# Attention heads: the row sums of the three-tile chunk are issued two steps later, and three sums of norms one step later

### What does this kernel compute?

```python
x = x + _layernorm(_L0_attn_ref(_layernorm(x), Wq, bq, Wk, bk, Wv, bv, Wo, bo))
x = x + _layernorm(_L0_ffn_ref(_layernorm(x), weight, w_scale, bias))
# attention, per head:
q, k, v = x @ Wq + bq, x @ Wk + bk, x @ Wv + bv
probs = softmax(q @ k.T * D ** -0.5 + causal)
y = probs @ v            # then all heads: y @ Wo + bo
# linear layer:
scale = max(|x|) / 127;  q = round(x / scale);  out = (q @ weight.T) * scale * w_scale + bias
```

### Which lines change?

A chunk with fewer than six key tiles gets its row sums two steps later. In the first plan that is the first chunk of each head: from step 5 to step 7. Its split stays in step 10 and its combining in step 14, because these were already set by the combining before. In the second plan no chunk is that short. Beside it a sum of norms isn't put on the fourth step behind a combining, if the next one of its kind leaves room. In the first plan the combinings stand in steps 6, 14, 19, 24, 37 and 54 of a head, and three sums of norms move by one step: that of the first queries from 10 to 11, one of keys from 28 to 29 and one of queries from 41 to 42.

```diff
+        self.late = [2 if len(ks) < 6 else 0 for ks in self.keys]
         self.split_at, self.comb_at = [], []
         last = LAG + 6
         for c in range(self.NC):
             end = self.first[c + 1] - 1
-            self.split_at.append(max(end + LAG + 1, last + 1))
+            self.split_at.append(max(end + LAG + 1 + self.late[c], last + 1))
             self.comb_at.append(max(self.split_at[-1] + 3, last + 5))
             last = self.comb_at[-1]
         taken = {(x + d) % self.N for x in self.comb_at for d in (-2, -1, 0, 1, 2, 3)}
+        near = {(x + 4) % self.N for x in self.comb_at}
         self.bound_at = {}
         for j in sorted(self.bounds):
             at = self.done[j] + 3
-            while at % self.N in taken:
+            limit = min(d for i, (kind, _) in enumerate(jobs) if kind == jobs[j][0]
+                        for d in (self.done[i], self.done[i] + self.N) if d > self.done[j])
+            while at % self.N in taken or (at % self.N in near and at + 1 < limit):
                 at += 1
...
+    def sums_due(self, g):
+
+        for late in (2, 0):
+            u = g - LAG - late
+            if 0 <= u < H * self.N and self.ends[u % self.N] and \
+                    self.late[self.steps[u % self.N][0]] == late:
+                return u
+        return None
...
                 if 0 <= u < H * N:
                     values(u)
-                    if pl.ends[u % N]:
-                        sums(u)
+                if pl.sums_due(s) is not None:
+                    sums(pl.sums_due(s))
```

### Where does the old version spend its time?

One profiled execution on the slowest core, in us unless ns is written; L12 is line 12 of the kernel. 1 busy time (PEld: TensorE's weight loads), 2 busy tenths in 40 slices (PEclk: granted clock), 3 DMA queues, 4 the chain that ended last, 5 costly groups with the idle time before them and its releaser, 6 DMA issues.

```text
span 2217.4 us, 35276 instructions; the slowest of 8 cores (2164.5 to 2217.4 us)
## 1 busy us (share of the span) xinstructions
PE 2086.4 (94%) x11037; PEld 973.6 (44%) x11252; DVE 1380.0 (62%) x2403; ACT 1003.5 (45%) x1437; POOL 245.3 (11%) x444
## 2 busy tenths in 40 slices
PE   4799999999999999999999999999799999999997
PEld 2454444444444444444444444444344444444443
DVE  4552311566676676676666666666667777777776
ACT  4650000456555555655565565556633333333332
POOL 0000100010011011101100110112101111111111
PEclk9999999999999999999999999999999999999999
DMA  8743211120221021012202210245443433333322
GB/s 225 206 148 86 60 49 53 35 41 9 42 43 35 16 43 41 15 35 43 41 10 42 43 32 19 40 87 109 179 156 92 127 114 114 112 111 102 106 104 77
DMA packets 167392, 168.67 MB, mean 76 GB/s; under 512 B 135842, under 2 KB 146594, under 8 KB 158498
## 3 DMA queue, kind: packets, MB, share of 16 engines
q1 hardware_dynamic: 157412, 124.38, 18.4%
q0 software_dynamic: 9792, 41.95, 9.3%
HBM read 140.61 MB, written 44.04 MB: 83 GB/s over the span
## 4 chain that ended last, share of the span: by engine, by line
PE 81%; DVE 9%; issue 5%; DMA 3%; ACT 2%; DVEq 0%; POOL 0%; SPq 0%; ACTq 0%; POOLq 0%
PE ps L707 22%; PE ps L694 12%; PE ps L882 12%; PE ps L866 11%; PE ps L742 9%; PE ps L759 7%; PE ps L773 3%; DVE rb L1135 2%; DVE rb L1133 1%; PE ps L801 1%; DMA wv<-wv_p 1%; DMA xin<-x_seq 1%; DVE hi L1121 1%; DVE lo L1123 1%; PE ps L723 1%
## 5 line engine op out<-in xcount | busy, mean ns | idle before, releaser
L932 ACT ACTIVATE P<-ps,negb 128x512 bf16<-128x512 f32 (+2 forms) x1104 | 678.3, 618 | 494.3 <-PE ps L742 483.5
L707 PE MATMUL ps<-xT,wqk 128*128 128x384 bf16 (+1 forms) x2996 | 740.3, 354 | 3.5
L707 PEld LDWEIGHTS ps<-xT,wqk 128*128 128x128 bf16 x3072 | 297.7, 98 | 261.5 <-issue 5.3
L742 PE MATMUL ps<-kq 128*128 128x512 bf16 (+2 forms) x1086 | 377.9, 348 | 11.3 <-ACT P L932 9.7
L759 PE MATMUL ps<-P,v_sb 128*128 128x512 bf16 (+3 forms) x1073 | 368.7, 346 | 15.8 <-DVE P L1113 13.5
L694 PE MATMUL ps<-wv,xT 128*128 128x512 bf16 x1312 | 295.9, 383 | 8.8 <-DMA wv<-wv_p 6.7
L882 PE MATMUL ps<-xT,qx 128*128 128x512 bf16 x1317 | 291.8, 379 | 1.4
L866 PE MATMUL ps<-xT,yj 128*128 128x512 bf16 x1191 | 273.2, 379 | 1.3
L694 PEld LDWEIGHTS ps<-wv,xT 128*128 128x128 bf16 x1344 | 131.7, 99 | 164.3 <-issue 15.4
L882 PEld LDWEIGHTS ps<-xT,qx 128*128 128x128 bf16 x1344 | 131.4, 98 | 158.7
L1066 DVE TENSOR_SCALAR kq<-ps,bqk 128x384 bf16<-128x384 f32 (+1 forms) x192 | 131.1, 683 | 102.6 <-PE ps L707 101.8
(11 more groups left out here) (91 smaller groups left out, 1621.7 us busy)
## 6 DMA issues: line engine op xcount, KB each, us to landing
xin<-x_seq SPq DMA_DIRECT2D x21, 1024.0 KB, 6.6
x<-x_seq SPq DMA_DIRECT2D x21, 1024.0 KB, 5.0
out<-x SPq DMA_DIRECT2D x20, 1024.0 KB, 3.8
v_g<-vst SPq DMA_DIRECT2D x84, 128.0 KB, 1.7
v_sb<-v_g SPq DMA_DIRECT2D x16, 672.0 KB, 4.9
yj<-yt_h SPq DMA_DIRECT2D x21, 512.0 KB, 5.8
wv<-wv_p POOLq DMA_DIRECT2D x16, 512.0 KB, 11.2
wqk<-wq_p POOLq DMA_DIRECT2D x16, 512.0 KB, 5.2
```

Source lines behind the costliest of these rows:

```text
L707: mm = pe.matmul(ps[:, JOB + job % 2, 0:n * 128], wqk[p][:, 0 if kind == "q" else 1, kc, :], xt_cols(pl, a, n, kc), start=(kc == 0), stop= ...
L742: pe.matmul(ps[:, S_BANK + s % 2, q0 * 128:n * 128], k_cols(pl, h, kt, 1), q_cols(pl, h, a + q0, n - q0), start=True, stop=True).then_inc( ...
L932: a.activation(P[:, s % RP, q0 * 128:m], ps[:, S_BANK + s % 2, q0 * 128:m], AF.Exp, bias=negb[:, k:k + 1], scale=SCALE).then_inc(S["exp_ok ...
```

### How fast was the old version?

| what | value |
|---|---|
| median of 3 runs | 2218.87 us (2214.02 to 2327.83) |
| profiled execution | 2219.18 us, span 2217.4 us on core 0 |
| spans of cores 0, 2, 4, 6 (first plan) | 2217.4, 2214.9, 2211.5, 2210.4 us |
| spans of cores 1, 3, 5, 7 (second plan) | 2164.5, 2165.2, 2171.2, 2167.9 us |
| TensorE matmul (PE) busy | 2086.4 us, 94% of the span |
| VectorE (DVE) busy | 1380.0 us, 62% |
| ScalarE (ACT) busy | 1003.5 us, 45% |
| chain that ended last | PE 81%, DVE 9%, issue 5%, DMA 3%, ACT 2% |

### What happened to the run time?

The edit saved 0.8% of the run time.

| what | before | after |
|---|---|---|
| runs behind the ratio, us | 2214.02 to 2219.83 | 2200.68 to 2206.36 |
| ratio, 95% interval | | 0.992 (0.9894 to 0.9947) |
| profiled execution, us | 2219.18 | 2206.36 |
| spans of cores 0, 2, 4, 6 | 2217.4, 2214.9, 2211.5, 2210.4 | 2204.6, 2198.6, 2198.2, 2197.1 |
| spans of cores 1, 3, 5, 7 | 2164.5, 2165.2, 2171.2, 2167.9 | 2152.3, 2148.3, 2149.1, 2147.8 |

The change makes the kernel 0.8% faster: 0.008 x 2219 = 17.8 us, 12 to 24 us by the interval.

The account below looks back on a forecast made before the run. The prediction took TensorE, through the heads of the first plan's cores, as the bound. Its single gain, 0.44 us in each of 15 heads, gave 2218.9 - 6.6 = 2212.3 us; it predicted 2212 us, between 2204 and 2219.

Parts of the forecast that it names:

- both waits hang on one run of VectorE, so moving the sum of norms of the first queries from step 10 to 11 only hands its wait on: Steps 10 and 11: waits of 0.74 and 0.89 us share one VectorE run; the first is handed on whole.
- the early sums are worth 0.44 us in each of 15 heads: First chunk's row sums, issued in step 7, let step 6's combining begin 0.44 us earlier per head, 6.6 us in all.
- the moves from 28 to 29 and 41 to 42 do nothing: Two later sums of norms in each head: moving them gains nothing, as the waits are about one per head.

### Why was the prediction right in its mechanism and wrong in its sum?

The step that failed is the sum. The prediction took one gain, 0.44 us in each of 15 heads or 6.6 us, as the whole, put the sums of norms that move from step 28 to 29 and from 41 to 42 at nothing, and held no term for TensorE's clock. The runs showed 7.6 us for the first gain, 3.5 us for the move from 41 to 42 and about 3.7 us for the clock.

The main cause of the measured gain: the first chunk's row sums no longer stand ahead of the combining in step 6, so VectorE's run of reciprocals, scaling and split begins 0.54 us earlier in each of 14 heads, and TensorE does those sums while it would idle for that run. In the traces its clock then no longer falls behind that idling. With the late row sums alone the kernel was 12.9 us faster (ratio 0.9942, 0.9925 to 0.996), with the moved sums of norms alone not measurably (0.9993, 0.9975 to 1.0011); the whole change gave 0.992 (0.9894 to 0.9947).

- The step "both waits hang on one run of VectorE, so moving the sum of norms of the first queries from step 10 to 11 only hands its wait on" was right. With that move alone steps 5 to 11 took 9.16 us against 9.17, and the 10.3 us of waiting before the sums of norms came back as 10.7 us before the values. From the combining to the second chunk's row sums it is 6.59 us before, after, and with the late row sums alone. In the cores of the second plan, where no row sums wait behind it, the same move took the wait of 14.2 us away for good, but those cores don't set the end.
- The step "the early sums are worth 0.44 us in each of 15 heads" had the right mechanism and too small a size: 0.54 us, in 14 heads, 7.6 us. The 0.44 was read from the start of the sums to the start of the next scores; the 0.10 us between the values ahead and the sums goes with them. The first head has no combining in step 6, and of the 15 others the last gains nothing (steps 5 to 11 take 11.09 us before and with the late row sums alone).
- The step "the moves from 28 to 29 and 41 to 42 do nothing" was half wrong. The first does nothing (steps 28 and 29 take 2.02 us before and after); the second gives 0.23 us in each of 15 heads, 3.5 us, although with the three moves alone it didn't show in the time: in that trace the clock fell in more heads, 19 of 56 instead of 9. I had counted one attributed wait per head at the matmuls, and left out that the weight loads of the same line idle a second time, in step 41, 0.53 us in each of 15 heads.
- What the sum didn't hold at all was TensorE's clock. Behind the idling of steps 10 and 11 it fell to half in 9 of 56 heads (the middle 14 of four cores), for the 3.08 us of steps 12 and 13 in one such head against 1.58 at full clock, and such a head took 77.5 instead of 75.85 us: 1.65 us. With the row sums late this happened in no head, with or without the moved sums of norms, and every execution of these kernels that the comparisons use had a mean granted clock of 0.990 to 0.991 on the four cores, against 0.986 to 0.989 in ten of the kernel before. That is 9 x 1.65 / 4 = 3.7 us for a mean core of the first plan, and 6.6 us for core 0, which had four such heads and ended last.
- The Trainium skill, "TensorE: Matmul & The Clock Gate", section "Part 1: The HAM clock gate", says that the clock has a half and a full level, set by how busy the engine has been, as seen in a window that runs on freely. The traces here agree: the stretches show 0.50 and 1.00, and of otherwise equal heads only some are hit, 9 of 56.

The terms make 7.6 + 3.5 + 3.7 = 14.8 us for a mean core of the first plan, within the measured 12 to 24 us; between the first and the last scores these four cores lost 16.4, 14.3, 12.4 and 14.1 us. The forecast range ended at 2204 us, and two of the three runs behind the ratio lie below it: two small terms left out and one read too small, all on the same side.

Left open: which part of the shorter idling keeps the clock up. With the sum of norms moved and the first row sums left in step 5, the idling was as long as before but both waits stood in step 11, and more heads were hit (23 of 56, and 19 with all three moves). These are counts of one execution each, and whether the waits standing together is the reason was not tried apart.

### What carries over to other kernels?

When an engine waits twice on one run of another, the waits are one: moving the work of the first wait hands it to the second, and what gains is starting the other engine's run sooner and putting work with time to spare into its shadow. Where one step of a loop idles, look at the granted clock of the steps right behind it in every iteration, since some of them may be paying twice. A short wait of a matmul can be missing from its own row and show only as "issue" at its weight load. Look at both, but don't add them: here 14 waits stood in both, and the weight load's idle time was more than what could be won.

### What did the hardware show that was not expected?

TensorE's clock fell although it never stood still for long: in a head before, its longest waits were 0.74 and 0.89 us with matmuls between them, whether the clock then fell or not. With the sum of norms moved alone, steps 10 and 11 of a hit head on core 2 had it busy 2.74 of 4.41 us, and then ran at 0.55; with the late row sums alone it was busy 2.74 of 3.87 us and stayed at 1.00. Not every head with the longer idling is hit, so this shows what came before a fall and no rule for it. The stretches of steps 10 and 11, then 12 and 13, with the sum of norms moved alone and then with the late row sums alone:

```profile
640.25:644.66 4.41, 2.74 (x18) 1.12 (x17) 4.02 (x7) 1.63 (x3) 0.00 (x0) 1.00 0.55 113
644.66:647.49 2.83, 2.83 (x11) 1.13 (x10) 1.18 (x2) 1.52 (x3) 0.00 (x0) 0.55 1.00 228
```

```profile
633.34:637.21 3.87, 2.74 (x18) 1.07 (x17) 3.48 (x6) 1.63 (x3) 0.00 (x0) 1.00 0.61 125
637.21:638.79 1.58, 1.58 (x11) 0.79 (x10) 0.81 (x2) 1.14 (x3) 0.00 (x0) 1.00 0.72 165
```
